# One state-space and expert layer on one core: the last chunk's tail in two halves, and two small moves in the first chunk

**Profile.** How to read it: one execution, slowest core, us unless ns; L and a number is a source line. 1 busy time by engine, 2 the same in 40 slices (tenths; PEclk the granted TensorE clock), 3 DMA queues, 4 the chain that set the end, 5 groups by cost and what they waited for, 6 DMA issues and landing times. The chain is left out here.

```text
span 1765.6 us, 37949 instructions
## 1 busy us (share of the span) xinstructions
PE 1486.4 (84%) x15106; PEld 1138.1 (64%) x15106; DVE 1547.7 (88%) x1830; ACT 1259.8 (71%) x2051; POOL 1371.8 (78%) x987
## 2 busy tenths in 40 slices
PE   6788888888898888888888888888889888888874
PEld 3556666666676666666666666666667666666663
DVE  4888989898898989989899998989999899998871
ACT  6777777777777777776777867777777777777531
POOL 1787787977879788886888878797887978888870
PEclk9999999999999999999999999999999999999986
DMA  4103030120303103030120303112030301203001
GB/s 134 61 5 117 2 118 28 61 85 14 132 1 109 37 38 108 2 122 23 62 85 14 132 2 108 37 52 95 14 132 2 109 25 38 96 2 121 13 13 49
DMA packets 45846, 105.88 MB, mean 60 GB/s; under 512 B 9633, under 2 KB 35105, under 8 KB 37474
## 3 DMA queue, kind: packets, MB, share of 16 engines
q1 hardware_dynamic: 45666, 103.42, 16.6%
HBM read 86.10 MB, written 17.30 MB: 59 GB/s over the span
## 5 line engine op out<-in xcount | busy, mean ns | idle before, releaser
L948 POOL TENSOR_TENSOR hs<-hs,cb 128x1024 f32<-128x1024 f32 x512 | 1206.1, 2362 | 199.3 <-DVE hs L729 178.6
L454 ACT ACTIVATE da<-delta,a_neg 128x512 f32<-128x512 f32 x1024 | 669.3, 711 | 90.0 <-DVE hs L729 89.1
L729 DVE TENSOR_TENSOR_SCAN hs<-da,hlast,BX 128x512 f32<-128x512 f32 x512 | 613.6, 1261 | 70.5 <-PE BX L203 66.4
L729 DVE TENSOR_TENSOR_SCAN hs<-da,BX 128x512 f32<-128x512 f32 x512 | 582.7, 1201 | 69.0 <-PE BX L203 65.1
L225 PE MATMUL Y<-ident,hs 128*128 128x128 f32 x4096 | 528.6, 277 | 7.9 <-POOL hs L948 7.9
L225 PEld LDWEIGHTS Y<-ident,hs 128*128 128x128 f32 x4096 | 476.4, 143 | 82.8 <-issue 54.4
L203 PE MATMUL BX<-bd,uT 32*128 32x128 f32 x8192 | 303.8, 285 | 134.8 <-DVE hs L729 133.1
L203 PEld LDWEIGHTS BX<-bd,uT 32*128 32x128 f32 x8192 | 254.5, 188 | 201.1 <-DVE hs L729 184.0
L316 PE MATMUL PB<-w_out,ygT 128*128 128x256 f32 x512 | 135.5, 407 | 28.4 <-DVE x L824 27.0
L316 PEld LDWEIGHTS PB<-w_out,ygT 128*128 128x128 f32 x512 | 98.2, 202 | 52.0 <-DVE x L824 30.1
L243 PE MATMUL PA<-xnT,w_in 128*128 128x512 f32 x240 | 121.7, 630 | 10.2 <-DVE x L852 7.8
(11 more groups left out here) (123 smaller groups left out, 1459.8 us busy)
## 6 DMA issues: line engine op xcount, KB each, us to landing
cb<-c_scratch SPq DMA_DIRECT2D x64, 1024.0 KB, 4.7
x<-in_x SPq DMA_DIRECT2D x16, 512.0 KB, 3.9
x_scratch<-x2T SPq DMA_DIRECT2D x16, 512.0 KB, 2.6
out<-x SPq DMA_DIRECT2D x16, 512.0 KB, 2.9
xt<-in_x SPq DMA_DIRECT2D x15, 512.0 KB, 3.9
w_in<-in_in_wT SPq DMA_DIRECT2D x1, 1024.0 KB, 7.2
c_scratch<-dbc SPq DMA_DIRECT2D x64, 8.0 KB, 1.5
x2n<-in_x SPq DMA_DIRECT2D x1, 512.0 KB, 4.9
```

Source lines behind the costliest of these rows:

```text
L454: e.activation(da[:, k % DR, q, :], delta[:, g, :], ACT.Exp, scale=a_neg[:, g, n:n + 1]).then_inc(s_da, 1)
L729: e.tensor_tensor_scan(hs[:, k % HR, q, :], da[:, k % DR, q, :], BX[:, :].rearrange("p (t n) -> p n t", n=RT)[:, n % RT, :], hlast[:, g, n ...
L948: e.tensor_tensor(hs[:, k % HR, :, :], hs[:, k % HR, :, :], cb[:, Q * p:Q * p + Q, :], ALU.mult).then_inc(s_hc, 1)
```

**Timings so far.**

| what | value |
|---|---|
| median of 3 runs | 1771.11 us (1768.89 to 1772.63) |
| time of the profiled execution | 1769.63 us |
| its span in the trace | 1765.6 us |
| DVE busy | 1547.7 us (88%) |
| PE busy | 1486.4 us (84%) |
| POOL busy | 1371.8 us (78%) |
| ACT busy | 1259.8 us (71%) |

**Computes.**

```python
x = x + _L0_attn_ref(_layernorm(x), ...)     # x is (8, 1024, 256), f32
x = x + _L0_ffn_ref(_layernorm(x), ...)
# _L0_attn_ref, ED = 512, N = 16, R = 64
xp, z = split(einsum('bld,ed->ble', x, in_proj_w))
xc = silu(causal_depthwise_conv4(xp))
dt, Bm, Cm = split(xc @ x_proj_w.T)                    # 64, 16, 16 columns
delta = softplus(dt @ dt_proj_w.T + dt_proj_b)
h[l] = exp(delta[l] * -exp(A_log)) * h[l-1] + delta[l] * Bm[l] * xc[l]
out = ((sum_n h * Cm + D * xc) * silu(z)) @ out_proj_w.T
# _L0_ffn_ref, 128 hidden, 8 experts, top 2
out_shared = square(relu(xf @ Ws1)) @ Ws2
prob = trunc(softmax of the top two of xf @ Wr)        # 1 only if the gap underflows
out = out_shared + sum_e prob_e * (square(relu(xf @ W1[e])) @ W2[e])
```

**Modification.** The two extra rounds of the loop are gone, and code behind the loop finishes chunks 14 and 15. It uses the four BX banks, which are free after the last scan, beside PA, PB and Y[0], and takes chunk 15 in two halves of 256 tokens: residual, statistics, norm, transposes, expert and output each by half. Output-projection terms of channel groups 0 to 2 and the shared expert's matmuls of chunk 14 are put around the last two sums of Y. The residual input of chunk 15 is loaded into xt during step 16 of chunk 15. The gate test is done for chunks 0 to 14 ahead of the last gate, and for chunk 15 alone at the end.

In the first chunk the delta of group 1 moves behind the scans of steps 0 and 1, and the u made from it behind POOL's step 1. Chunk 2's input is loaded early, into x1; its norm moves to step 10 and its transposes from steps 1 and 2 to steps 24 and 26, both through PB. Sixteen matmuls on the identity, whose result is not read, stand at PE's start.

```diff
 BANK_B = {1: [("trc", 2, 0)], 2: [("o", -2, 0)], 4: [("yt", -1, 3)], 5: [("ut", 0, 1)], 6: [("dt", 0, 2)],
           9: [("ut", 0, 2)], 10: [("res", -1, 0)], 14: [("res", -1, 1)], 16: [("dt", 0, 3)], 19: [("ut", 0, 3)],
-          20: [("dt", 1, 0)], 22: [("otr", -1, 0)], 23: [("otr", -1, 1), ("z", 1, 1)], 24: [("hl", -1, 0)],
-          26: [("hl", -1, 1)], 28: [("ht", -1, 0)], 29: [("yt", 0, 2)], 30: [("dt", 1, 1)]}
+          20: [("dt", 1, 0)], 22: [("otr", -1, 0)], 23: [("otr", -1, 1), ("z", 1, 1)], 24: [("hl", -1, 0), ("trc0", 2, 0)],
+          26: [("hl", -1, 1), ("trc0", 2, 1)], 28: [("ht", -1, 0)], 29: [("yt", 0, 2)], 30: [("dt", 1, 1)]}
...
+                if stage in ("trc", "trc0"):
+                    if (stage == "trc0") != (c == 0):
+                        continue
+                    stage = "trc"
...
         def x_in(c):
-            return x2n if c == 1 else xt
+            return x2n if c == 1 else x1 if c == 2 else xt
...
+        def pe_shared_prev(e, kk):
+            bank = Y[0][:, :] if kk == 0 else BX[:, CH:2 * CH]
+            for t2 in range(2):
+                t = 2 * kk + t2
+                mm = e.matmul(bank[:, t2 * DM:(t2 + 1) * DM], hT[:, t * P:(t + 1) * P], w_s2[:, :], start=True,
+                              stop=True)
+            mm.then_inc(e_sp, 1)
+
+        def pe_out_last(e, h, groups):
+            for g in groups:
+                for t2 in range(2):
+                    t = 2 * h + t2
+                    mm = e.matmul((PA, PB)[h][:, t2 * DM:(t2 + 1) * DM], ygT[:, g, t * P:(t + 1) * P], w_out[:, g, :],
+                                  start=(g == 0 and t2 == 0), stop=(g == G - 1), skip_group_check=True)
+            if g == G - 1:
+                mm.then_inc(e_o, 1)
+
         def tensor(e):
             e.wait_ge(s_ident, 1)
+            for _ in range(16):
+                e.matmul(Y[1][:, 0:P], ident[:, :], ident[:, :], start=True, stop=True)
...
-            for c in range(NQ + 2):
+            for c in range(NQ):
...
-                    if s in (1, 2) and on(c + 2):
+                    if s in (1, 2) and c > 0 and on(c + 2):
                         pe_trc(e, c + 2, s - 1)
+                    if s in (24, 26) and c == 0:
+                        pe_trc(e, 2, s // 2 - 12)
...
+
+            e.wait_ge(s_pa_out, len(a_use))
+            e.wait_ge(s_pb_out, len(b_use))
+            e.wait_ge(s_gm, G * NQ - 1)
+            pe_shared_prev(e, 0)
+            pe_out_last(e, 0, range(G - 1))
+            pe_sum(e, S * NQ - 2)
+            pe_out_last(e, 1, range(G - 1))
+            e.wait_ge(s_scan, Q * S * NQ)
+            pe_shared_prev(e, 1)
+            pe_sum(e, S * NQ - 1)
+            e.wait_ge(s_gm, G * NQ)
+            for t in range(TB):
+                mm = e.transpose(BX[:, t * P:(t + 1) * P], gate[(NQ - 1) % 2][:, t, (G - 1) * P:G * P], ident[:, :])
+            mm.then_inc(e_yt, 1)
+            for h in range(2):
+                e.wait_ge(e_yt_out, h + 1)
+                pe_out_last(e, h, (G - 1,))
+            for h in range(2):
+                e.wait_ge(e_xn, h + 1)
+                for kk in range(KD):
+                    for t in (2 * h, 2 * h + 1):
+                        lo = (2 + h) * CH + kk * CH // 2 + (t % 2) * P
+                        mm = e.transpose(BX[:, lo:lo + P], x2n[:, t, kk * P:(kk + 1) * P], ident[:, :])
+                mm.then_inc(e_tr, 1)
+            for h in range(2):
+                e.wait_ge(e_tr_out, h + 1)
+                e.wait_ge(e_sp_out, 2)
+                for t2 in range(2):
+                    t = 2 * h + t2
+                    lo = h * CH + t2 * (F + NE)
+                    for kk in range(KD):
+                        mm = e.matmul(BX[:, lo:lo + F + NE], x2T[:, kk, t * P:(t + 1) * P], w_hr[:, kk, :],
+                                      start=(kk == 0), stop=(kk == KD - 1))
+                mm.then_inc(e_hl, 1)
+            for h in range(2):
+                e.wait_ge(e_relu, h + 1)
+                for t2 in range(2):
+                    lo = (2 + h) * CH + t2 * P
+                    mm = e.transpose(BX[:, lo:lo + P], h_tok[:, 2 * h + t2, :], ident[:, :])
+                mm.then_inc(e_ht, 1)
+            for h in range(2):
+                e.wait_ge(e_ht_out, h + 1)
+                e.wait_ge(e_res, h + 1)
+                for t2 in range(2):
+                    t = 2 * h + t2
+                    mm = e.matmul((PA, PB)[h][:, t2 * DM:(t2 + 1) * DM], hT[:, t * P:(t + 1) * P], w_s2[:, :], start=True,
+                                  stop=True)
+                mm.then_inc(e_sh, 1)
...
             act_exp(e, 3)
-            act_norm(e, 2)
             act_exp(e, 4)
-            for c in range(NQ + 2):
+            for c in range(NQ):
...
-                    if s in (1, 2) and on(c + 2):
+                    if s == 10 and c == 0:
+                        act_norm(e, 2)
+                    if s in (1, 2) and c > 0 and on(c + 2):
                         act_trc(e, c + 2, s - 1)
+                    if s in (24, 26) and c == 0:
+                        act_trc(e, 2, s // 2 - 12)
...
+
+
+            e.wait_ge(e_yt, 1)
+            e.wait_ge(s_pb, b_use["res", NQ - 2, 1] + 1)
+            for h in range(2):
+                e.activation(ygT[:, G - 1, h * CH // 2:(h + 1) * CH // 2], BX[:, h * CH // 2:(h + 1) * CH // 2],
+                             ACT.Copy).then_inc(e_yt_out, 1)
+            e.wait_ge(e_sp, 2)
+            for h in range(2):
+                e.wait_ge(s_sh2, NQ + h)
+                for t in (2 * h, 2 * h + 1):
+                    ins = e.activation(x2n[:, t, :], xt[:, t, :], ACT.Identity, bias=shift2[:, t:t + 1],
+                                       scale=rstd2[:, t:t + 1])
+                ins.then_inc(e_xn, 1)
+            e.wait_ge(s_x2o, 16 * (NQ - 1))
+            for h in range(2):
+                e.wait_ge(e_tr, h + 1)
+                e.activation(x2T[:, :, h * CH // 2:(h + 1) * CH // 2],
+                             BX[:, (2 + h) * CH:(3 + h) * CH].rearrange("p (k t) -> p k t", k=KD),
+                             ACT.Copy).then_inc(e_tr_out, 1)
+            for h in range(2):
+                e.wait_ge(e_hl, h + 1)
+                e.activation(h_tok[:, 2 * h:2 * h + 2, :],
+                             BX[:, h * CH:h * CH + 2 * (F + NE)].rearrange("p (t f) -> p t f", t=2)[:, :, 0:F],
+                             ACT.Relu).then_inc(e_relu, 1)
+            for h in range(2):
+                e.wait_ge(e_ht, h + 1)
+                e.activation(hT[:, h * CH // 2:(h + 1) * CH // 2], BX[:, (2 + h) * CH:(2 + h) * CH + 2 * P],
+                             ACT.Square).then_inc(e_ht_out, 1)
+            act_gap(e, NQ - 1)
 
 
...
             dve_delta(e, 0, 0)
             for p in range(1, NR):
                 dve_bd(e, 0, p)
-            dve_delta(e, 0, 1)
-            for c in range(NQ + 2):
+            for c in range(NQ):
...
+                    if s == 1 and c == 0:
+                        dve_delta(e, 0, 1)
...
+
+            dve_shared_prev(e, 0)
+            dve_prob(e, 0, NQ - 1)
+            dve_gate(e, NQ - 1, G - 1)
+            dve_shared_prev(e, 1)
+            e.wait_ge(s_xr, 16 * NQ)
+            for h in range(2):
+                e.wait_ge(e_o, h + 1)
+                e.tensor_tensor(xt[:, 2 * h:2 * h + 2, :], xt[:, 2 * h:2 * h + 2, :],
+                                (PA, PB)[h][:, :].rearrange("p (t d) -> p t d", t=2), ALU.add).then_inc(e_res, 1)
+                e.wait_ge(e_res, h + 1)
+                e.wait_ge(s_mv2, TB * (NQ - 1))
+                for t in (2 * h, 2 * h + 1):
+                    e.bn_stats(st2[:, t, :], xt[:, t, :]).then_inc(s_st2, 1)
+                e.wait_ge(s_st2, TB * (NQ - 1) + 2 * (h + 1))
+                e.wait_ge(s_sh2, NQ - 1)
+                for t in (2 * h, 2 * h + 1):
+                    e.bn_aggr(mv2[:, t, :], st2[:, t, :]).then_inc(s_mv2, 1)
+            for h in range(2):
+                lg = BX[:, h * CH:h * CH + 2 * (F + NE)].rearrange("p (t f) -> p t f", t=2)[:, :, F:F + NE]
+                e.wait_ge(e_relu, h + 1)
+                e.wait_ge(s_gap, NQ - 1)
+                for t2 in range(2):
+                    e.max(top8[:, 2 * h + t2, :], lg[:, t2, :]).then_inc(s_max, 1)
+                e.wait_ge(s_max, TB * (NQ - 1) + 2 * (h + 1))
+                e.tensor_tensor(is_top[:, NQ - 1, 2 * h:2 * h + 2, :], lg,
+                                top8[:, 2 * h:2 * h + 2, 0:1].broadcast_to([P, 2, NE]), ALU.is_ge).then_inc(e_top, 1)
+            for h in range(2):
+                e.wait_ge(e_sh, h + 1)
+                e.wait_ge(e_xn, h + 1)
+                e.tensor_tensor(xt[:, 2 * h:2 * h + 2, :], xt[:, 2 * h:2 * h + 2, :],
+                                (PA, PB)[h][:, :].rearrange("p (t d) -> p t d", t=2), ALU.add).then_inc(e_add, 1)
+            e.wait_ge(e_top, 2)
+            dve_prob(e, NQ - 1, NQ)
...
             pool_u(e, 0, 0)
-            pool_u(e, 0, 1)
```

(104 more changed lines are left out.)

**After the run.** Faster: a run takes 1.5% less time than it did.

The changed kernel took 1742.61 us (median of 4 runs, 1741.49 to 1746.22) against 1770.64 us for the kernel before (median of 4 runs, 1768.89 to 1772.63): 28.0 us less, a ratio of 0.9845 with a 95% interval of 0.9827 to 0.9863. I had predicted 1749 us with a range of 1745 to 1755; the direction was right, but the gain was larger than forecast: the time lies 2.4 us under the range.

What follows compares the result with a forecast made beforehand. DVE and the BX handoff bound the middle, left unchanged; at the end stages wait serially. From 1771.1 us, 20 us less at the end and 2 us at the start gave 1749 us, range 1745 to 1755.

Steps and rivals of the forecast that it cites:

- what bounds the tail: End of the kernel: nothing overlaps, one stage waits for the next, 41.95 us from last gate to flag.
- the way from gate to norm: Tail, behind the last gate: work by halves brings the second half's norm to about 1729.8 us instead of 1740.34 us.
- the stages from the norm to the flag: Tail, behind the norm: 20.3 us fall to about 11 us, with the flag at 1740.8 us.
- the delay of the last gate: Tail: matmuls put before the last sum make the last gate about 3 us later, near 1721.7 us.
- putting the second group's delta behind the first scans: Start, first chunk: the first scan can begin 3.5 us earlier than 43.15 us.
- the later delta: Start: it frees PA about 1.5 us later for the second pair of scans, so about 2 us of gain remain.
- the norm moved to step 10: Start, first chunk: it may take back some of the 2 us gain; no size given.
- the steady part: Middle of the kernel: DVE and the handoff of BX set the pace, and the diff leaves those steps alone.
- the slower pattern: Steady steps after the shifted start: 1.5 us more in each of 15 chunks, about 1774 us; slower had chance 0.015.

Runs made afterwards that it cites:

- norm early: The changed kernel with chunk 2's norm on ACT put back ahead of the fifth exp of the first chunk: 1747.62 us, ratio 0.9872.
- the first experiments: Four kernels: halves without overlap 1754.53 us, projection behind the gate 1751.79, kernel before with TensorE kept busy 1764.67, residual load late 1750.55; kernel before beside them 1774.98.

**Why the prediction was right or wrong.**

The change was made to the end of the last chunk and to the start of the first; I had said that 20 us would go at the end and 2 us at the start, to 1749 us. The kernel went from 1770.64 to 1742.61 us, 28.0 us.

**The main cause.** The gain is a shorter tail. Behind the last scan the kernel before ran one stage after another for 46.44 us until the flag; the changed kernel needs 23.66 us, and these 22.78 us are four fifths of the gain. Undone one at a time, three parts of it cost: the overlap of the two halves 8.58 us (nearly every stage made to wait for both halves, else the same), the early load of the last residual input 4.76 us (loaded after chunk 14's store again), and the projection's three quarters ahead of the last gate 2.07 us. The fourth is TensorE's clock: the kernel before with idle matmuls put into TensorE's waits, and nothing removed, went through that stretch in 39.25 us, 7.19 us less, with the granted clock at 0.95 in place of 0.66. These four overlap (without the halves' overlap the clock fell to 0.84, with the late load to 0.82), so that their sum of 22.60 us comes close to 22.78 us is chance, and none is a separate share. Each is clear of the 0.4 us by which the stretch differed between three executions with the same tail, and the projection's place is the smallest. What the free BX banks (no turns on PB) and the earlier gate test are worth was not tested.

**Right: what bounds the tail, and the way from gate to norm.** I had said that one stage waits for the next there, that work put ahead of the last gate would delay it, and that the norm of the second half would start 8.1 us behind it. That way took 7.96 us, where the kernel before took 21.63 us. Moving the projection's three quarters back behind the gate made the gate 2.69 us earlier and the flag 2.07 us later, so the move does pay.

**Wrong: the sum has no term for TensorE's clock in the new tail.** I named the old tail's mean clock, 0.65, and did not ask what it would be once the waits were gone. Two terms were mis-sized. The first is the stages from the norm to the flag: I put them at 11 us, and they took 9.40 us, at a granted clock of 0.82 where the kernel before had 0.50. There 8 instructions of the hidden layer took 2.18 us and the shared expert's two groups of 4 took 3.76 us; the changed kernel took 2.94 us for 16 and 2.00 us for the two groups. At the old lengths its stages would be some 3 us longer, an estimate from these rows, so the clock is large enough to cover the missing 1.6 us; the forecast gave only their sum, and which part of it was too long can't be read from it. How directly the clock sets this term shows in four executions with the same code from the norm on: it took 9.01, 9.40, 9.64 and 9.83 us where the hidden layer's 16 instructions took 2.55, 2.94, 3.18 and 3.36 us, and the rest 6.46 or 6.47 us each time. The second is the delay of the last gate: I put it at 3 us, and it was 1.81 us (6.30 against 4.49 us from the last scan). The projection itself delayed the gate by 2.69 us, close to my figure. But the last sum ahead of it took 1.04 us for 8 instructions where the kernel before took 1.97 us: with the projection moved back the gate came 0.88 us nearer to the last scan than in the kernel before. The Trainium skill, in "TensorE: Matmul & The Clock Gate", section "What's actually happening", says that "the default state is throttled, and activity releases the throttle"; the kernel before with added idle matmuls, which went from 0.66 to 0.95, agrees. Together with the way to the norm these terms make 2.9 us of the miss.

**Not foreseen: 2 us outside the profiled span.** The forecast had no term for the time beyond the span, so it took it to be fixed. It was 4.03 us before and 1.95 us in the changed kernel, which makes 2.1 us of the miss, and 1.77 to 1.82 us in the kernel before with TensorE kept busy. So it does not need the change's code: matmuls added in the tail are enough. The granted clock behind the flag doesn't explain it, as it was 0.50 both in the kernel before and in the one with added matmuls. What happens in those 2 us no trace shows, and it stays open.

**Partly right at the start, and wrong about the norm.** I had said that putting the second group's delta behind the first scans would start them 3.5 us earlier, that the later delta would free PA 1.5 us later so that 2 us remain, and that the norm moved to step 10 might take some back. The first scan did start 3.06 us earlier, PA's next group of matmuls 1.99 us later, the second pair of steps 1.41 us earlier, and the last scan ended 2.86 us earlier, which makes 0.9 us of the miss if it is all the start's. The norm's move did the opposite of what I had said. With the norm put back the second pair began at 54.06 us, and at 52.18 us in an execution of the changed kernel's head in which TensorE likewise fell to the half clock there: the move gives 1.9 us and takes none. With the delta put back in front it began at 51.28 us, inside the 49.93 to 52.18 us of four executions with the changed kernel's head. The step that failed is where I looked: I followed DVE, while DVE after its first scans waits for ACT's scaled copy for the conv taps (3.46 us in the changed kernel), and the 2.07 us norm stood in front of that copy on ACT. The delta's move alone mostly turned a wait ahead of the scans into one behind them. How much of the start's gain reaches the end is uncertain: the same head code put chunk 1's first scan anywhere from 142.84 to 147.06 us, the latest in the execution at the half clock, and the kernel before had it at 146.66 us. The early load and the 16 warming matmuls were not taken back in any run.

These three (2.9, 2.1 and 0.9 us) make 5.9 of the 6.4 us between 1749 and 1742.61 us; the kernel before ran 0.5 us faster than the 1771.1 us that I had counted from.

**Right in this pair: the steady part.** From chunk 1's first scan to the start of the last four scans it took 1562.77 us before and 1562.59 us after; the slower pattern that I gave as the strongest way to the other side did not come in this pair.

**What to carry to other kernels.**

In a serial tail, price TensorE's stages at the clock that the new tail will have, not at the one in the rows of the old: a tail at 0.66 of the clock can be 7 us cheaper in 46 us with nothing removed. Then look at which load is issued behind a store, and cut the tokens in two so that engines take turns: here taking them back cost 4.8 and 8.6 us. At a start, a wait that is moved ahead of or behind an instruction is still there; follow the engine that ends it (ACT here), and clear what stands in front of it.

**What the hardware showed that I had not expected.**

**The same steps in two lengths.** From chunk 1's first scan to the start of the last four, code that no edit touches took 1562.5 to 1562.8 us in three executions (before, changed, norm early) and 1565.6 to 1566.5 us in the five others. Together with the spread at the start this put the last four scans of four executions with the same code up to there anywhere from 1706.57 to 1713.00 us; the kernel before itself ran from 1764.97 to 1776.72 us. In the eight runs of it beside the first experiments, the fastest (1768.34 us) had the highest mean granted clock, 0.974, and the slowest (1776.72 us) the lowest, 0.966. So on this kernel a cost of 2 us is read from a stretch of the trace and not from the median. What sets the two lengths was not found.

**DVE held by POOL.** The gate test for the first 15 chunks reads both operands from SBUF. Timeline of the changed kernel:

```profile
1709.10 4.69 POOL L1114 TENSOR_TENSOR hs<-hs,cb 128x1024 f32<-128x1024 f32 x2 [1.28 <-DVE hs L846]
...
1711.86 2.45 DVE L965 SCALAR_TENSOR_TENSOR prob<-den,is_top 128x480 f32<-128x480 f32 x1
```

It took 2.45 us, ending 0.52 us after POOL's product ended at 1713.79 us; the kernel before did the same for 512 columns in 0.69 us with POOL idle. The Trainium skill, in "SBUF — State Buffer", section "SBUF: two separate sides", says that a DVE instruction with two SBUF inputs and a GpSimd instruction that reads SBUF exclude each other for the whole instruction; this row agrees. Here it cost nothing, because the gate waited for PE's sum until 1717.66 us.

**An early load that delays others.** Chunk 2's input is now loaded ahead of the weights. The load of w_in took 8.3 to 9.8 us to land in the six executions with the early load, and 7.2 us in both without it. The last of the weights kept DVE waiting until 16.59 us instead of 13.99 us. What that costs does not show: the first products in BX began at 37.86 to 38.86 us with the early load and the 16 warming matmuls, and at 37.31 and 38.33 us without them.
